# One-hot rows of a group made by one VectorE operation in place of eight and of four, in a graph kernel on one core

## The edit

The eight `tensor_scalar` comparisons of a group in the edge loop (four tiles, src and dst blocks, 49 columns each) become one `tensor_tensor` comparison over 128 x 392, with the lane numbers spread over tiles and sides and the block numbers spread over the 49 columns. The output stays bf16. The four comparisons of a group of returned rows (128 columns each) become one over 128 x 512, by a helper that the kernel has already. Waits and signals stay as they were.

```diff
             def one_hot_rank(g, b):
                 if not (fixed(g) and g < 2):
                     dve.wait_ge(rank_mm, g)
-                for t in range(GT):
-                    for f in range(2):
-                        last = V.tensor_scalar(hot_r[b % 2][:, t, f * NB:(f + 1) * NB], lane[:, 0:NB],
-                                               blk2[:, bass.ds(g * GT + t, 1), f], None, ALU.is_equal)
-                last.then_inc(hot_done, 1)
+                V.tensor_tensor(hot_r[b % 2].rearrange("p t (f n) -> p t f n", f=2),
+                                lane[:, None, None, 0:NB].to_broadcast([P, GT, 2, NB]),
+                                blk2[:, bass.ds(g * GT, GT), :][:, :, :, None].to_broadcast([P, GT, 2, NB]),
+                                ALU.is_equal).then_inc(hot_done, 1)
...
                 if not (fixed(g) and g < 2):
                     dve.wait_ge(aggd_mm, 2 * g - 2)
-                for t in range(GT):
-                    last = V.tensor_scalar(hot_d[b % 2][:, t, :], lane[:, :],
-                                           d_buf[b // 4][:, (b % 4) * GT + t, ACW:DW], None, ALU.is_equal)
-                last.then_inc(hotd_done, 1)
+                one_hot_of(hot_d[b % 2], d_buf[b // 4][:, (b % 4) * GT:(b % 4 + 1) * GT, ACW:DW], g, hotd_done)
```

## What the kernel has to compute

```python
# layer 0: messages by edge, summed by row = src
W = _silu(_silu(r @ filt_w1 + b1) @ filt_w2 + b2) @ filt_w3 + b3      # r: radial basis of the edge's distance
msg = (x[col] @ node_w + node_b) * W
agg = jax.ops.segment_sum(msg, row, num_segments=x.shape[0])
# ... layer norm and gate ...
# layer 1: weighted means both ways
x_fwd = segment_sum(w * x[col, :c_half], row) / clip(deg_row, 1)
x_bwd = segment_sum(w * x[row, c_half:], col) / clip(deg_col, 1)
out = concatenate([x_fwd, x_bwd], axis=-1)
```

## Baseline

| | |
|---|---|
| time, median of 3 (lowest to highest) | 4693.75 us (4692.39 to 4694.92) |
| profiled execution: time, span | 4686.15 us, 4684.4 us |
| TensorE busy | 3526.6 us (75%) |
| VectorE busy | 2405.7 us (51%), 7105 instructions |
| ScalarE busy | 1605.8 us (34%) |
| GpSimd busy | 3407.3 us (73%) |
| chain that ended last | POOL 61%, issue 21%, PE 9%, DVE 3%, DMA 2% |
| L1318 (one-hot rows, edge loop) | 1568 operations, 267.5 us, mean 274 ns |
| L1567 (one-hot rows, returned) | 832 operations, 186.2 us, mean 298 ns |

### One profiled run, no edit

One profiled execution on the slowest core, in us unless ns is written; L12 is line 12 of the kernel. 1 busy time (PEld: TensorE's weight loads), 2 busy tenths in 40 slices (PEclk: granted clock), 3 DMA queues, 4 the chain that ended last, 5 costly groups with the idle time before them and its releaser, 6 DMA issues.

```text
span 4684.4 us, 76061 instructions
## 1 busy us (share of the span) xinstructions
PE 3526.6 (75%) x16356; PEld 2590.3 (55%) x16357; DVE 2405.7 (51%) x7105; ACT 1605.8 (34%) x4212; POOL 3407.3 (73%) x3664
## 2 busy tenths in 40 slices
PE   8999999999999999989999544454443655556553
PEld 6555555555555555557787444444443555555452
DVE  6556565555556565542327422222222866666666
ACT  4455545555555545546667211111110000000000
POOL 1777777777777777776764777777777777777775
PEclk9999999999999999999999555555555877777775
DMA  9554444444444444439993111111112444443445
GB/s 237 146 139 136 141 138 141 139 140 140 135 141 139 141 138 140 139 117 295 293 287 110 63 53 53 53 53 53 53 53 80 126 107 107 107 107 101 104 107 91
DMA packets 460153, 590.18 MB, mean 126 GB/s; under 512 B 65456, under 2 KB 380848, under 8 KB 460080
## 3 DMA queue, kind: packets, MB, share of 16 engines
q0 software_dynamic: 128512, 318.04, 22.8%
q1 hardware_dynamic: 331584, 271.50, 20.9%
HBM read 392.61 MB, written 197.07 MB: 126 GB/s over the span
## 4 chain that ended last, share of the span: by engine, by line
POOL 61%; issue 21%; PE 9%; DVE 3%; DMA 2%; POOLq 2%; SPq 1%; ACT 0%; DVEq 0%; ACTq 0%
POOL s_rows L533 16%; POOL d_rows L573 15%; POOL arena L525 15%; POOL arena L586 15%; PE ps L1056 7%; POOLq L309 1%; DMA arena<-x_half,idx 1%; PE ps L883 1%; DMA arena<-s_rows 1%; DVE arena L1578 1%; POOLq L310 1%; SPq L398 0%; DVE arena L1567 0%; DVE stats L1466 0%; DMA s_rows<-tpl_s 0%
## 5 line engine op out<-in xcount | busy, mean ns | idle before, releaser
L573 POOL DMA_INDIRECT d_rows<-arena,adr x832 | 805.1, 968 | 298.1 <-issue 251.3
L586 POOL DMA_INDIRECT arena<-x_half,idx x832 | 799.1, 960 | 253.5 <-issue 244.1
L525 POOL DMA_INDIRECT arena<-y_rows,idx x784 | 757.2, 966 | 306.0 <-issue 238.6
L533 POOL DMA_INDIRECT s_rows<-arena,adr x784 | 771.4, 984 | 256.9 <-issue 256.3
L1112 PE MATMUL ps<-agg,arena 128*128 x1664 | 414.9, 428 | 488.9 <-ACT arena L780 483.0
L987 PE MATMUL ps<-f3s,arena 128*128 128x256 f32 x3136 | 730.8, 386 | 37.1 <-ACT ps L668 33.9
L1164 PE MATMUL ps<-arena 128*128 128x128 f32 x1664 | 334.3, 363 | 503.3 <-DMA arena<-x_half,idx 474.1
L976 PE MATMUL ps<-arena,f2s 128*128 128x512 f32 x1568 | 705.1, 592 | 0.0
L987 PEld LDWEIGHTS ps<-f3s,arena 128*128 128x128 f32 x3136 | 582.9, 190 | 179.2 <-ACT ps L668 100.1
L1375 DVE TENSOR_TENSOR arena<-arena,ps 128x512 f32<-128x512 f32 x392 | 270.0, 689 | 785.2 <-PE ps L987 785.2
L1112 PEld LDWEIGHTS ps<-agg,arena 128*128 128x128 f32 x1664 | 356.8, 316 | 541.2 <-issue 541.0
(11 more groups left out here) (217 smaller groups left out, 5296.8 us busy)
## 6 DMA issues: line engine op xcount, KB each, us to landing
arena<-s_rows SPq DMA_DIRECT2D x104, 1048.0 KB, 5.8
arena<-d_rows SPq DMA_DIRECT2D x52, 1040.0 KB
arena<-de_rows SPq DMA_DIRECT2D x392, 128.0 KB, 3.7
d_rows<-arena,adr POOLq DMA_INDIRECT x832, 2.3
arena<-x_half,idx POOLq DMA_INDIRECT x832
s_rows<-tpl_s SPq DMA_DIRECT2D x98, 131.0 KB, 4.2
arena<-y_rows,idx POOLq DMA_INDIRECT x784, 3.4
s_rows<-arena,adr POOLq DMA_INDIRECT x784
```

Source lines behind the costliest of these rows:

```text
L525: pool.indirect_dma_start(gath[b][:, t, :], None, y_rows, bass.IndirectOffsetOnAxis(ap=idx[b][:, t:t + 1], axis=0)).then_inc(gathered[b], 16)
L533: pool.indirect_dma_start(s_rows, bass.IndirectOffsetOnAxis(ap=adr[b][:, t:t + 1], axis=0), msg[b][:, t, :], None).then_inc(scattered[b], 16)
L573: pool.indirect_dma_start(d_rows, bass.IndirectOffsetOnAxis(ap=adr2[b][:, t:t + 1], axis=0), drow[b][:, t, :], None).then_inc(scattered_d[ ...
L586: pool.indirect_dma_start(gath2[b][:, t, :], None, x1_half, bass.IndirectOffsetOnAxis(ap=idx2[b][:, t:t + 1], axis=0)).then_inc(gathered2[ ...
```

## Expected

GpSimd, issuing gathers and scatters end to end and not waiting for VectorE, was taken as the bound in both changed loops; path terms summed to 0 to 3 us off 4693.75, put at 4692 us, range 4686 to 4698.

## Measured

Change in run time: +0.83%.

The kernel with the change takes 4731.16 us (median of 8 runs, 4725.92 to 4734.43) against 4692.37 us (8 runs) for the kernel before: ratio 1.0083, 95% interval 1.0072 to 1.0094. It is slower by about 39 us. VectorE's busy time fell from 2405.7 to 2214.9 us, and the kernel lost time all the same.

A forecast was written before the change was run, and what follows sets the result against it.

The forecast's parts named there:

- VectorE's saving: VectorE's elapsed time: about 155 us saved in the edge loop and about 38 us in the last stage.
- the term on the path: Gain on the path setting the end: edge loop 0.6 us at most, last stage some 1 us, pipeline fill 1 us.
- The strongest way to the other side: Edge loop: wide operation hinders GpSimd's descriptor work, 0.05 us per group, 10 us in all, about 4703 us; slower 0.04.

## Review

### Why the prediction was wrong

The prediction was no change, 4692 us (4686 to 4698), with 0.04 for slower; the kernel came out at 4731 us, 0.83% slower.

What held. GpSimd's issues of indirect DMAs bound both changed stages, and VectorE was off the path in the sense that GpSimd did not wait for its results. The wide operations took 558 and 685 ns where 0.56 and 0.685 us were expected. VectorE's saving, 190.8 us of busy time, bought nothing.

The step that failed was the term on the path, taken as at most about 1 us for each stage on the ground that GpSimd showed only 0.6 and 0.9 us of idle time after VectorE. Idle time with a releaser shows waits for semaphores alone. A wait for a way into memory lies inside the issue's own duration, and that is where this one lay: the edge loop's scatters went from 984 to 1011 ns (784 of them, 20.9 us) and the last stage's gathers from 960 to 990 ns (832, 24.3 us), with the idle time unchanged.

The strongest way to the other side had been named in kind and mis-sized. It said that the wide operation could get in GpSimd's way, by 0.05 us per group in the edge loop, 10 us in all. The 0.05 us was the spread between the fastest and slowest issues of one stretch before (0.95 to 0.99 us, so 0.04), a gather and a scatter of which neither had met such an operation. After the change, 101 scatters met the wide operation and took 1.146 us in the mean, against 0.974 for those that met the product over the same 392 columns, which has an input in PSUM; that is 17.4 us; the last stage, which that estimate left out, cost more than the edge loop.

The main cause, as the runs show it: the new operation reads both inputs from SBUF, and the issue of an indirect DMA that GpSimd begins while it runs is held until it ends. Of the issues that began under it, with at least 0.15 us of it still to run, 107 of 110 scatters ended 0.84 to 0.86 us and 47 of 48 gathers 0.81 to 0.82 us after its end. With the two wide operations kept as they were, and only the lane numbers read from a copy in PSUM, the kernel took 4688.83 us against 4686.95, ratio 1.0001 (0.9992 to 1.0011), and no scatter or gather that met them took over 1.04 us. With the edge loop's part alone the ratio was 1.0039, with the last stage's alone 1.0054.

The old operations had one input in SBUF and a scalar per partition. Written as eight and four operations again, but with two inputs in SBUF, they made the kernel slow as well (ratio 1.0085, 1.0068 to 1.0102). In the last stage the four cost as much as the wide one (26.6 us of gathers against 24.3); in the edge loop the eight of 49 columns cost 5.5 us of scatters against 20.9, and why is open.

The change of VectorE's timing, which brings its later operations 0.8 us earlier, and its loads of instructions, which rose from 36 to 139 packets, are both still there in the kernel that reads PSUM, and that kernel is not slower. In the last stage of both the changed kernel and the one that reads PSUM, VectorE stands still 42 times for over 0.6 us with nothing that released it, 114 and 112 us in all and up to 3.9 us at a time, and never so in the kernel before; the loads are the likely reason. It has the slack.

The trace before had the sign. The like operation over 512 columns from which the prediction took the last stage's 0.685 us (it makes the one-hot rows of the stage between, from two inputs in SBUF) held the scatters that met it, and seven merges in a row near the end, each with two tiles from SBUF, held one gather:

```profile
2599.39 0.69 DVE L1488 TENSOR_TENSOR arena<-lane,rec 128x512 bf16<-128x512 f32 x1
2599.59 1.32 POOL L573 DMA_INDIRECT d_rows<-arena,adr  x1 [0.30 <-DVE arena L1500]
...
4598.78 1.92 DVE L1593 SCALAR_TENSOR_TENSOR agg<-arena,rdeg,agg 128x128 f32<-128x128 f32 x7
4598.86 2.66 POOL L586 DMA_INDIRECT arena<-x_half,idx  x1 [0.30 <-issue]
...
4601.82 0.94 POOL L586 DMA_INDIRECT arena<-x_half,idx  x1 [0.30 <-issue]
```

The scatter takes 1.32 us where those that met nothing took 0.95 to 0.97, and ends 0.83 us after the like operation (2600.08). All 7 scatters that began under that operation, with 0.15 us of it to run, ended 0.83 us after it; they were few, and cost little. The gather takes 2.66 where its neighbour takes 0.94 us, and ends 0.82 us after the seventh merge (4600.70). So the like operation was read for its duration alone. The other neighbour, the product over 392 columns from which the edge loop's 0.56 us was taken, reads PSUM, and none of the 174 scatters that met it was above 0.98 us.

The Trainium skill, SBUF — State Buffer, section Who interferes with whom, has the rule: VectorE and GpSimd share one pair of ports, a VectorE instruction with two SBUF inputs "contends with a GpSimd instruction that reads SBUF", and the one that comes second is blocked until the first is done. The trace agrees (scatters of 1.146 us against 0.974, and none held with an input in PSUM). The same section infers that descriptor generation is not held by such an operation, as it needs the pair's write side; here indirect DMAs are held by one such operation by up to 0.7 us (a gather of 1.64 us against 0.94), and the measurement decides. An indirect DMA has its list of addresses in SBUF, which would be the read; that it is this read was argued, not shown.

### What to carry to other kernels

Where GpSimd issues indirect DMAs end to end, an engine with slack can still set the end: before merging VectorE operations, look at where the inputs of the new one lie, and keep one in PSUM, or a scalar per partition, rather than two in SBUF. An operation with one input is not free of it either: in the kernel before, the addition over 128x256 f32 (one input in SBUF, 0.28 us) held gathers of the edge loop up to 1.21 us. Look for waits inside durations, not only in idle time: sort the bounding engine's operations by what the other engine was running, and the ones that collide stand out. Fewer and faster instructions on an engine off the path are worth nothing by themselves.

### What the runs showed of the hardware that was not expected

A held issue ends 0.81 to 0.87 us after the VectorE operation that held it, by the kind of issue, and what counts is what VectorE runs in the first 0.1 us or so of the issue. A wide operation that had begun before the issue and ran on past its first 0.15 us held it (154 of 158 in the trace after). One that began 0.15 to 0.9 us after it left it at 0.94 to 1.04 us, over 156 such gathers of the last stage. Between lie 12 gathers of 1.62 to 1.64 us: there the wide operation began 0.1 to 0.15 us into the gather, behind the row of one-input comparisons of the rows summed forth (L1556), which had been running since before it, without a gap. Two scatters with the wide operation at that place, with no such row before it, were not held (0.97 us).

Two SBUF inputs are not the only way to hold an issue. The one-input addition over 128x256 f32 (`tensor_scalar`, 0.28 us, where a two-input operation of that width takes 0.42) held 9 of the 10 gathers that began under it in the trace before, to 0.84 to 0.87 us after its end, and gathers that began up to 0.06 us ahead of it as well:

```profile
721.60 1.20 POOL L525 DMA_INDIRECT arena<-y_rows,idx  x1 [0.30 <-issue]
721.65 0.28 DVE L1359 TENSOR_SCALAR arena<-arena 128x256 f32<-128x256 f32 x1
```

The one-input comparisons of 49 columns held none of the 179 scatters that met them before (the longest 1.04 us), and those of 128 columns 8 of 261 gathers, to 1.07 us at most. What sets the addition apart was not tested.

Operations with two SBUF inputs in a row can hold an issue through the whole row: four over 128 columns 1.66 us, seven 2.66 us. Eight over 49 columns mostly did not.

A shorter program can load more instructions: with 5109 VectorE instructions executed in place of 7105 the loads went from 36 to 139 packets, while either half of the change alone had 35. It cost nothing here.
